# Two unrolled copies of TensorE's segment sums folded into one register loop

**Trace summary.** The page is one execution under the profiler, slowest core; times in us unless marked ns, Lnnn a source line. Parts: engine busy times, 40 slices in busy tenths (PEclk is TensorE's granted clock), DMA queues, the critical chain, the costliest instruction groups (busy, mean ns, idle before and its releaser), DMA issues.

```text
span 4386.7 us, 63199 instructions
## 1 busy us (share of the span) xinstructions
PE 2957.0 (67%) x17022; PEld 2225.6 (51%) x17023; DVE 2775.5 (63%) x4667; ACT 718.4 (16%) x2399; POOL 3331.3 (76%) x3337
## 2 busy tenths in 40 slices
PE   6993444444222222222279999999999999999998
PEld 5772444443222222211156666676666776666666
DVE  7775434443222222211179998898997999999997
ACT  0000000000000000000043333333332333333322
POOL 7777777777777777777777777777777777777775
PEclk9999555555555555555599999899997999999998
DMA  2002111111111111111111111111111111111111
GB/s 51 11 11 44 38 38 42 37 37 28 16 15 15 15 15 15 15 14 14 16 31 30 29 29 28 28 29 30 27 30 26 29 31 29 28 29 30 29 28 14
DMA packets 224268, 115.46 MB, mean 26 GB/s; under 512 B 148848, under 2 KB 212145, under 8 KB 223953
## 3 DMA queue, kind: packets, MB, share of 16 engines
q0 software_dynamic: 106496, 54.74, 9.4%
q1 hardware_dynamic: 106281, 39.22, 4.0%
q10 hardware_dynamic: 11280, 19.53, 1.4%
HBM read 108.30 MB, written 4.92 MB: 26 GB/s over the span
## 4 chain that ended last, share of the span: by engine, by line
POOL 67%; issue 22%; DVE 4%; PE 3%; DMA 3%; DVEq 1%; POOLq 0%; ACT 0%; ACTq 0%
POOL g L338 67%; DMA g<-table,idx 3%; PE ps L505 2%; PE ps L560 1%; DVE onehot L777 1%; DVE ef L907 0%; DVE hn L924 0%; ACT q L455 0%; DVE msg_b L986 0%; DVE prod_b L970 0%; ACT root L417 0%; POOLq L336 0%; DVE stat L686 0%; DVE stat L689 0%; DVE stat L687 0%
## 5 line engine op out<-in xcount | busy, mean ns | idle before, releaser
L338 POOL DMA_INDIRECT g<-table,idx x3072 | 3009.4, 980 | 946.4 <-issue 920.8
L505 PE MATMUL ps<-onehot,g 128*33 128x68 f32 x2816 | 350.9, 317 | 1031.5 <-DMA g<-table,idx 968.1
L611 PE MATMUL ps<-w_s,hid 128*128 128x256 f32 x3328 | 899.7, 417 | 69.2 <-DVE prod_a L981 67.1
L611 PEld LDWEIGHTS ps<-w_s,hid 128*128 128x128 f32 x3328 | 644.0, 204 | 512.0 <-issue 414.8
L505 PEld LDWEIGHTS ps<-onehot,g 128*33 128x33 f32 x2816 | 311.2, 174 | 1068.5 <-issue 1012.0
L986 DVE TENSOR_REDUCE msg_b<-prod_b 128x128 f32<-128x1024 f32 x416 | 828.6, 1992 | 0.0
L789 DVE TENSOR_TENSOR acc_a<-acc_a,ps 33x68 f32 (+1 forms) x416 | 89.9, 216 | 1094.7 <-PE ps L505 1066.6
L599 PE MATMUL ps<-ef,w_s 32*64 32x512 f32 x832 | 468.2, 643 | 0.2
L443 ACT ACTIVATE hid<-ps,b_s 64x512 f32<-64x512 f32 x416 | 282.3, 679 | 1063.0 <-PE ps L599 1062.9
L505 PEld LDWEIGHTS ps<-onehot,prod_a 128*128 128x128 f32 x3328 | 410.1, 197 | 81.8 <-DVE msg_b L995 64.5
L505 PE MATMUL ps<-onehot,prod_a 128*128 128x68 f32 x3328 | 415.9, 280 | 37.9 <-DVE msg_b L995 37.8
(11 more groups left out here) (108 smaller groups left out, 1883.1 us busy)
## 6 DMA issues: line engine op xcount, KB each, us to landing
g<-table,idx POOLq DMA_INDIRECT x3072
ef<-edge_t SPq DMA_DIRECT2D x208, 128.0 KB
ef<-src_rows ACTq DMA_DIRECT2D x31, 512.0 KB, 3.8
idx<-src_chunks SPq DMA_DIRECT2D x416, 4.0 KB
g<-x_rows,idx POOLq DMA_INDIRECT x256
sh<-sh_chunks SPq DMA_DIRECT2D x208, 16.0 KB, 1.7
table<-hn ACTq DMA_DIRECT2D x1, 1600.0 KB, 7.3
table<-hn ACTq DMA_DIRECT2D x25, 64.0 KB, 1.6
```

Source lines behind the costliest of these rows:

```text
L338: pool.indirect_dma_start(out=g[:, j, t, 0:FEAT], out_offset=None, in_=table, in_offset=bass.IndirectOffsetOnAxis(ap=idx[:, j, t:t + 1], a ...
L505: mm = pe.matmul(ps[0:m, S_BANK + b, col:col + WIN], r, oh(t), start=(t == 0), stop=(t == TILES - 1))
L611: mm = pe.matmul(w_ps[h][:, t, :], hid[:, h, P * t:P * t + P], w2_s[:, :], start=True, stop=True)
```

**Old kernel.**

| what | us |
|---|---|
| time, median of 3 (4376.4 to 4383.81) | 4380.74 |
| the profiled execution's own time | 4388.83 |
| its span | 4386.7 |
| TensorE matmuls, busy | 2957.0 (67%) |
| VectorE, busy | 2775.5 (63%) |
| GpSimd, busy | 3331.3 (76%) |
| gathers of table rows (line 338), 3072 of them, busy | 3009.4, 0.980 each |
| idle time of GpSimd just before those gathers | 946.4 |

**Task.**

```python
h = relu(layernorm(x))
msgs = (h * norm_src[:, None])[src]                       # layer 1
agg = segment_sum(msgs, dst) * norm_dst[:, None]
x = x + relu(agg @ weight + bias)

h = relu(layernorm(x))                                    # layer 2
w = (relu(edge_feat @ W1 + b1) @ W2 + b2).reshape(e, 4, 8, 8)
s_e, v_e = h[:, :8][src], h[:, 8:].reshape(n, 8, 3)[src]
m0 = 0.25 * (einsum('ei,eio->eo', s_e * sh0, w[:, 0]) + einsum('eim,em,eio->eo', v_e, sh1, w[:, 3]) / sqrt(3))
m1 = 0.25 * (einsum('ei,em,eio->eom', s_e, sh1, w[:, 1]) + einsum('eim,eio->eom', v_e * sh0, w[:, 2]))
x = x + skip(h) + concat(segment_sum(m0, dst), segment_sum(m1, dst))
```

**Change tried.**

`onehot_x` and TensorE's separate `more_windows` are gone. For each chunk TensorE loads the chunk's span and runs one register loop over its windows; each pass adds 1 to a register and waits on a semaphore of the layer (`opened`) against it. VectorE counts that semaphore up once at the start, once for each further window that it has written (now into `onehot` itself), and once after it has added the sums of a chunk's last window. VectorE waits for segment sums against a register too. In layer 2 further windows of a chunk now come right behind its first one, where they came one chunk later before.

```diff
--- before.py
+++ after.py
@@ -82,7 +82,6 @@
         g = sb("g", [P, RING, TILES, FEAT + 1])
         sh = sb("sh", [P, RING, TILES, 4])
         onehot = sb("onehot", [P, 2, TILES, WIN])
-        onehot_x = sb("onehot_x", [P, TILES, WIN])
         dst_x = sb("dst_x", [P, TILES])
         ef = sb("ef", [P, RING // 4, CHUNK])
         hid = sb("hid", [P, 2, 512])
@@ -169,8 +168,8 @@
 
         slots_opened = sem("slots_opened")
         root_asked, root_given = sem("root_asked"), sem("root_given")
-        x_copied, x_shifted, x_onehot, x_seg, x_added = (
-            sem(n) for n in ("x_copied", "x_shifted", "x_onehot", "x_seg", "x_added"))
+        x_copied, x_shifted, x_added = (sem(n) for n in ("x_copied", "x_shifted", "x_added"))
+        opened = [sem(f"opened{k}") for k in range(2)]
 
         rows_ready = sem("rows_ready")
         mid_go, mid_chain, fin_go = sem("mid_go"), sem("mid_chain"), sem("fin_go")
@@ -474,8 +473,7 @@
 
         @block.tensor
         def _(pe):
-            extra = pe.alloc_register("pe_extra")
-            pe.reg_mov(extra, 0)
+            windows = [counter(pe, f"pe_windows{k}") for k in range(2)]
 
 
             deg = ps[:, H_BANK, 0:NR]
@@ -506,22 +504,19 @@
                                        start=(t == 0), stop=(t == TILES - 1))
                 mm.then_inc(done, 1)
 
-            def more_windows(c, lhs, j, b, layer):
+            def window_sums(c, lhs, j, b, done, layer):
+
                 span = pe.value_load(row_i[0:1, 1, bass.ds(c, 1)], min_val=0, max_val=NODES)
-                with pe.If(span > WIN - 1):
-                    with pe.Fori(WIN, span + 1, WIN):
-                        pe.reg_add(extra, extra, 1)
-
-                        pe.wait_ge(x_onehot, pe.snap(extra))
-                        segment_sums(lambda t: onehot_x[:, t, :], lhs, j, b, x_seg, layer)
+                with pe.Fori(0, span + 1, WIN):
+                    pe.reg_add(windows[layer], windows[layer], 1)
+                    pe.wait_ge(opened[layer], pe.snap(windows[layer]))
+                    segment_sums(lambda t: onehot[:, b, t, :], lhs, j, b, done, layer)
 
             def take(n, c, j, b, rows):
 
-                lhs = [rows]
                 pe.wait_ge(onehot1_ready, n + 1)
                 wait(pe, added1, n - 1)
-                segment_sums(lambda t: onehot[:, b, t, :], lhs, j, b, seg1_done, 0)
-                more_windows(c, lhs, j, b, 0)
+                window_sums(c, [rows], j, b, seg1_done, 0)
 
             def early_norms(e):
 
@@ -623,11 +618,9 @@
                     weights(*half(i, j, 2))
                     hidden(*half(i, j, 4))
                     weights(*half(i, j, 3))
-                    if not (isinstance(c, int) and c == 0):
-                        more_windows(c - 1, messages_of(1 - b), j, 1 - b, 1)
                     pe.wait_ge(messages_ready, c + 1)
                     wait(pe, added2, c - 1)
-                    segment_sums(lambda t: onehot[:, b, t, :], messages_of(b), j, b, seg2_done, 1)
+                    window_sums(c, messages_of(b), j, b, seg2_done, 1)
                     if j in LOOKS:
                         next_block(pe, blocks2, final_blocks(pe, c - 1), out_block)
 
@@ -651,13 +644,15 @@
                 mm.then_inc(fin_ready, 1)
 
             over_iterations(pe, layer2)
-            more_windows(CHUNKS - 1, messages_of((CHUNKS - 1) % 2), 0, (CHUNKS - 1) % 2, 1)
 
             other_blocks(pe, blocks2, out_block)
 
         @block.vector
         def _(dve):
             extra = dve.alloc_register("dve_extra")
+            sums = [counter(dve, f"dve_sums{k}") for k in range(2)]
+            dve.sem_inc(opened[0], 1)
+            dve.sem_inc(opened[1], 1)
             copied = dve.alloc_register("dve_copied")
             dve.reg_mov(extra, 0)
             dve.reg_mov(copied, 0)
@@ -793,6 +788,11 @@
                 return (dve.value_load(row_i[0:1, 0, bass.ds(c, 1)], min_val=0, max_val=NODES - 1),
                         dve.value_load(row_i[0:1, 1, bass.ds(c, 1)], min_val=0, max_val=NODES))
 
+            def wait_sums(layer):
+
+                dve.reg_add(sums[layer], sums[layer], 1)
+                dve.wait_ge((seg1_done, seg2_done)[layer], dve.snap(sums[layer]))
+
             def more_windows(c, b, base, span, layer):
                 with dve.If(span > WIN - 1):
                     dve.reg_add(copied, copied, 1)
@@ -803,10 +803,10 @@
                         n = dve.snap(extra)
                         dve.tensor_scalar(dst_x[:, :], dst_x[:, :], -float(WIN), None, ALU.add).then_inc(x_shifted, 1)
                         dve.wait_ge(x_shifted, n)
-                        dve.tensor_tensor(onehot_x[:, :, :], iota_all[:, None, 0:WIN].to_broadcast([P, TILES, WIN]),
+                        dve.tensor_tensor(onehot[:, b, :, :], iota_all[:, None, 0:WIN].to_broadcast([P, TILES, WIN]),
                                           dst_x[:, :, None].to_broadcast([P, TILES, WIN]),
-                                          ALU.is_equal).then_inc(x_onehot, 1)
-                        dve.wait_ge(x_seg, n)
+                                          ALU.is_equal).then_inc(opened[layer], 1)
+                        wait_sums(layer)
                         at = nc.s_assert_within(base + off, min_val=0, max_val=NODES - 1)
                         add_sums(at, b, layer, x_added)
                         dve.wait_ge(x_added, n)
@@ -857,10 +857,11 @@
             def take(n, c, b):
 
                 base, span = bounds_of(c)
-                dve.wait_ge(seg1_done, n + 1)
+                wait_sums(0)
                 wait(dve, added1, n)
                 add_sums(base, b, 0, added1)
                 more_windows(c, b, base, span, 0)
+                dve.sem_inc(opened[0], 1)
 
             def beside_early(i):
 
@@ -999,10 +1000,11 @@
 
             def join_sums(c, b, base, span):
 
-                dve.wait_ge(seg2_done, c + 1)
+                wait_sums(1)
                 wait(dve, added2, c)
                 add_sums(base, b, 1, added2)
                 more_windows(c, b, base, span, 1)
+                dve.sem_inc(opened[1], 1)
 
             def layer2(i):
```

**Outcome.** The kernel now needs 0.81% more time.

The kernel with the change takes 4414.09 us (median of ten, 4400.07 to 4435.98), the kernel before it 4381.96 us in the same comparison (4376.4 to 4384.79). The ratio is 1.0081, 95% interval 1.0062 to 1.0099. The times also scatter more: over 36 us, where before they lay within 9.

What follows compares the result with a forecast made beforehand. GpSimd's gathers were taken to pace both layers, with TensorE's additions inside its slack and only 1 to 2 us in all left at the layers' ends. Forecast: no change, 4382 us, between 4368 and 4405 us.

Steps and rivals of the forecast that it cites:

- no change, because GpSimd's gathers pace both layers: Both layers: GpSimd issues gathers one behind the other, eight making about 10.1 us a chunk; 0.66 for within 0.2%.
- fixed slack of 1.4 us a chunk: TensorE, each chunk: 8.66 us when catching up, load and branch included, against 10.1 us paced, leaves 1.4 us.
- a loop of 0.3 to 0.8 us: TensorE, around each chunk's sums: the new register loop costs 0.3 to 0.8 us a pass, inside the slack.
- The ring of eight absorbs single delays: Ring slots for gathered rows: eight of them take in single TensorE delays; no time was given for this.
- Layer 1 costs nothing, although TensorE now waits for the previous chunk's addition: Layer 1: TensorE already waits 821.7 us for gathered rows, so its new wait for the previous addition costs nothing.
- The rival of 2 us a pass for leaving and re-entering the loop: TensorE's instruction stream stalls; 208 chunks exceed the slack by 0.6 us each, 125 us, about 4506 us; slower had 0.22.

Runs made afterwards that it cites:

- the later runs: The six follow-up runs after the main comparison: four on one chip, where the kernel before took 4394.09 us, two on another, where it took 4384.30 us.
- the first four experiments: One chip: before plus one load behind the wait, 0.9997; after with only the loop behind, 1.0018; load and loop ahead, 1.0011; two idle matmuls added, 1.0021.

**Why the prediction was wrong.**

**Forecast: no change, because GpSimd's gathers pace both layers.** The pacing was read rightly. With the change GpSimd still waits 0.3 us ahead of each gather and hardly ever for a ring slot (0.3 us in all from 2400 to 4300 us), and its last gather ends 6.2 us later. But the kernel does not end with the gathers. With the change the last chunk's rows are taken 25.5 us after the last gather, 5.9 us before; these 19.6 us are most of the 27.3 us between the two spans.

**The step that failed: that TensorE has a fixed slack of 1.4 us a chunk (10.1 us between paced sums, 8.66 us when it catches up) and a loop of 0.3 to 0.8 us fits in it.** The size was somewhat off: sums start about 1.05 us after the messages where it was 0.06, some 0.6 us of it for the load of the span, 0.2 us for entering the loop and 0.1 us for the count and the wait inside it. Where TensorE catches up, a chunk still takes 8.66 us with the loop, so the cost of the instructions is not what failed. What failed is that the slack was taken as fixed. First, it is smaller than 1.4 us on the average: a chunk with an output block took 15.8 us from sums to sums (3033.18 to 3048.95 us before the change), and of eight chunks at 10.1 us this one and seven of 8.66 us leave some 4.4 us, about 0.5 us a chunk (an estimate). Second, and this made the loss, it holds only while TensorE's clock stays at 2.4 GHz. Idle pieces of up to 1.5 us ahead of the sums, where 0.5 us was the longest, were followed by half speed: over layer 2 the mean granted clock fell from 0.94 to 0.91, which is some 128 us more at half speed, or 64 us of TensorE's work. TensorE then falls behind the gathers and still is at the end.

**The main cause of the 0.8%: the load of the span and the loop entry together hold the sums back by about 1 us behind the messages; where TensorE has nothing else queued it stands idle for that time, and its clock is at half speed for longer.** With the load and the loop entry moved ahead of the wait, and all else of the change kept, the kernel took 1.0011 times the time before (1.0001 to 1.0020) at a clock of 0.94. With the delay left at 1.03 us but filled with two matmuls whose result nobody reads, the ratio was 1.0021 (1.0011 to 1.0031) at a clock of 0.96, although TensorE had more work. The change itself gave 1.0081 and, on another chip, 1.0073, both at 0.91. Away from the output blocks, half speed in layer 2 came to 75 us before the change and 167 us with it; 16 of these 18 pieces begin right behind an idle piece of over 1.1 us ahead of the sums. Idle pieces of 1 us or more at this place numbered 22 with the change, and none before it, none with load and loop entry ahead of the wait, and none with the gap filled. That the delay costs time by the idling itself doesn't fit: TensorE's idle time in all was less with the change (65.6 us against 88.3 us from 2400 to 4300 us). Over the whole span the clock was 0.751 to 0.760 in eleven of the twelve executions of the first comparison, and 0.764 to 0.772 in all 44 of the kernel before on the two chips of the later runs.

**The load or the loop alone** is nearly free: with only the load behind the wait the ratio was 0.9997, with only the loop 1.0018. The costs don't add up. With the load alone there were already 20 idle pieces of 1 us or more ahead of the sums, 1.3 us at most, and 280 us at half speed in layer 2 against 242 us before and 372 us with the change; TensorE had made up for that by the end, where the last rows were taken 5.4 us after the last gather.

**"The ring of eight absorbs single delays"** held for GpSimd, which waited 0.3 us for it. It also let the delay pile up unseen: a lag that the ring takes in is paid at the end if nothing works it off.

**Layer 1 costs nothing, although TensorE now waits for the previous chunk's addition**: right. TensorE's first matmul after layer 1 starts 2.3 us earlier than before.

**The rival of 2 us a pass for leaving and re-entering the loop** did not occur: catching up, TensorE still does a chunk in 8.66 us with the loop (3004.35 to 3013.01 us in the profile of after).

**What stays open.** The loss isn't in proportion to the delay. With two loads behind the wait, a delay of 1.43 us, it was 0.4%, and that run also had stalls of 2.7 us about every eighth chunk, ahead of matmuls (line 599) for which TensorE waited at most 0.3 us in the other kernels. Why one pattern of gaps brings the clock down more than another was not settled (idle pieces of up to 3.0 us ahead of the weights, before the change, were followed by less half speed than those of 1.5 us ahead of the sums with it), nor whether the 0.1 to 0.2% that stay with the gap removed or filled belong to the loop or to the gathers. The kernel after was not timed on the chip of the first four experiments.

**What to carry to other kernels.**

Put register loads, loop entries and branches ahead of the wait that releases an engine's work: behind it, each stands on the path from one engine to the next, and here they hid only while TensorE had matmuls queued. Slack of TensorE is not a number of microseconds a pass: before spending it, look at the granted clock and at how long the idle pieces become. And when a ring keeps the pacing engine free of waits, look at the end of the kernel for the queue that it hides.

**What the runs showed of the hardware.**

- A register load from SBUF on TensorE's sequencer put the sums at least 0.67 us after the messages instead of 0.05 us, some 0.6 us for one load; two put them 1.31 us or more after them.
- Entering the loop and a semaphore increment took 0.23 us (0.42 - 0.19). The Trainium skill, page "Advanced Engine Details and Errata", section "Control Flow Timing", has about 51 ns for a plain branch and about 108 ns for a compare-and-branch. If the entry is one of each, their sum of 0.16 us is an estimate for it, somewhat below what was measured with the increment in it.
- More work went with a faster kernel: with two useless matmuls a chunk added to the kernel after, the clock in layer 2 was 0.96 instead of 0.91 and the ratio to before 1.0021 instead of 1.0073 to 1.0081 (on different chips, each against before on its own).
- In one execution of the kernel after, TensorE had its full clock also at the end of layer 1 (1.00 from 2000 to 2200 us, 0.50 in the other profile of that kernel), and the time was the same: 4419.5 us against 4414.0 us of span. The clock of this stretch, where TensorE is busy for 46.6 of 200 us, made no difference to the time of this kernel.
